# K and V ahead of the queries, FFN products in an earlier group, and reciprocals on ScalarE: a transformer block on eight cores

## The diff under test

Four parts. (1) Keys and values of tiles 0 to 3 are made before the first query product, the second piece of x is loaded ahead of Wq, and Wq comes in two halves, each centred when it is there. (2) Transposes of a query tile come in the slot after the one in which they were. (3) The FFN products of the first group of rows (8 units of 8 matmuls) run in blocks 2 to 9, in group 0 itself, are added to x and stored in scratch; units 0 to 7 then do only their 4 matmuls by Wo in the blocks of group 1. Loads of the FFN operands and weights come earlier. (4) The inverse of a denominator is exp(-ln(d)) on ScalarE in place of a reciprocal on VectorE, and the PSUM pair comes free after the logarithm.

```diff
-UNIT_RUNS = {1: [4, 4, 4], 2: [3, 3, 2, 2, 2], 3: [2, 2, 2, 2, 2, 1, 1]}
+UNIT_RUNS = {1: [2, 1, 1], 2: [3, 3, 2, 2, 2], 3: [2, 2, 2, 2, 2, 1, 1]}
...
+F_BLOCK = {2 + f: f for f in range(8)}
...
-    free.append(("norm", 16))
+    free.append(("ln", 16))
...
 # loads at the start, in the DMA queue's order
-            e.dma_start(out=A3(WQ, [[1024, 8], [1, 1024]]), in_=d_wq[:]).then_inc(wq_ld, 16)
+            e.dma_start(out=A3(XT + 4096, [[512, 8], [1, 512]]), in_=d_xt[1]).then_inc(xt_ld[1], 16)
             e.dma_start(out=A(XR + 1024, 1024), in_=d_xr[1]).then_inc(xr_ld[1], 16)
...
+            for half in range(2):
+                e.dma_start(out=A3(WQ + 512 * half, [[1024, 8], [1, 512]]), in_=d_wq[half]).then_inc(wq_ld[half], 16)
+                if half == 0:
+                    e.dma_start(out=A(XR + 2048, 1024), in_=d_xr[2]).then_inc(xr_ld[2], 16)
+                    e.dma_start(out=A(XO, 1024), in_=d_xo[0]).then_inc(xo_ld[0], 16)
             e.dma_start(out=A(XO + 1024, 1024), in_=d_xo[1]).then_inc(xo_ld[1], 16)
-            e.dma_start(out=A3(XT + 4096, [[512, 8], [1, 512]]), in_=d_xt[1]).then_inc(xt_ld[1], 16)
...
 # loads between the stages
             stored(8)
             load_quad(0)
+            for i in range(2):
+                e.wait_ge(st_x[i], 16 * 3)
+            for t in range(4):
+                e.dma_start(out=A(f_act(t), 1024), in_=s_x[t]).then_inc(fa_ld, 16)
+            store_q(14)
             store_k(31)
+            for i in range(2):
+                e.wait_ge(st_x[i], 16 * 12)
+            e.wait_ge(p_tx, 48)
+            e.wait_ge(p_qb, NO)
+            load_wd(0)
             store_q(15)
             stored(NT)
...
             load_quad(1)
...
+            for t in range(4):
+                e.dma_start(out=A(f_x(t), 1024), in_=d_xo[t]).then_inc(fx_ld, 16)
+            load_wd(1)
             for half in range(2):
-                e.dma_start(out=A3(W + 6144 * half, [[512, 8], [1, 512]]), in_=s_w[half]).then_inc(w_ld, 16)
                 e.dma_start(out=A3(W + 6144 * half + 4096, [[512, 4], [1, 512]]), in_=d_wo[half]).then_inc(w_ld, 16)
...
 # TensorE, first stage
             latents(0)
+            e.wait_ge(wk_ld, 32)
+            keys_values(0)
+            e.wait_ge(c_ld, 48)
+            latents(1)
+            keys_values(1)
+            key_transposes(0)
+            column_means(0)
+            keys_values(2)
+            key_transposes(1)
+            column_means(1)
+            keys_values(3)
+            key_transposes(2)
+            for n in range(NT):
+                c, i = n // 4, n % 4
+                if i == 3 and 1 <= c < 7:
                     latents(c + 1)
+                if n >= 4 and n < NT - 1:
+                    keys_values(n)
+                if n % 2 == 1 and n >= 3:
+                    query_transposes((n - 3) // 2)
+                if n < 2:
+                    e.wait_ge(v_wc, 2 + n)
+                queries(n)
+                if n == NT - 1:
+                    keys_values(n)
+                if n >= 4:
+                    key_transposes(n - 1)
+                if job_in(n - 1) is not None:
+                    quantised_transposes(job_in(n - 1), min(8, max(2, c + 1 + (i == 3))))
+            key_transposes(31)
...
 # TensorE, attention
                 if k >= 3:
                     kind, n = FREE[k - 3]
-                    e.wait_ge(a_e if kind == "exp" else v_nm, n)
+                    e.wait_ge(a_e if kind == "exp" else a_ln, n)
...
+            def ffn_ahead(f, lo, hi):
+
+                half, t = f // 4, f % 4
+                if lo == 0:
+                    if t == 0:
+                        e.wait_ge(wd_ld[half], 16)
+                    if f == 0:
+                        e.wait_ge(fa_ld, 64)
+                    if f:
+                        e.wait_ge(v_f, f)
+                for k in range(lo, hi):
+                    m = mm(bank(7), A(f_act(t) + 128 * k, 128), A(W + 6144 * half + 512 * k, 512),
+                           k == 0, k == 7)
+                if hi == 8:
+                    m.then_inc(p_f, 1)
...
             for b in range(NB):
                 scores(2 * b)
+                if b == 0:
+                    query_transposes(15)
+                    e.wait_ge(v_qe, NO)
+                    e.wait_ge(a_tk, NT)
+                if b in F_BLOCK:
+                    ffn_ahead(F_BLOCK[b], 0, 4)
                 if RUNS[b] is not None:
                     u, lo, hi = RUNS[b]
+                    if u == 0 and lo == 8:
+                        e.wait_ge(v_f, 8)
...
                     unit(u, lo, hi)
                 if DEN_IN[b] is not None:
                     denominators(DEN_IN[b])
+                if b in F_BLOCK:
+                    ffn_ahead(F_BLOCK[b], 4, 8)
                 scores(2 * b + 1)
                 for s in AV_IN[b]:
                     values(s)
...
 # ScalarE, attention
+            def reciprocals(q):
+
+                e.wait_ge(p_den, q + 1)
+                if q:
+                    e.wait_ge(v_nm, q)
+                else:
+                    e.wait_ge(v_xd, 24)
+                e.activation(rcp[:], bank(2 * (DENPAIR[q] % 3)), AF.Ln).then_inc(a_ln, 1)
+                e.wait_ge(a_ln, q + 1)
+                e.activation(rcp[:], rcp[:], AF.Exp, scale=-1.0).then_inc(a_rc, 1)
+
             for s in range(NS):
                 parts = STEPS[s][2]
+                if s % 2 == 1 and DEN_IN[s // 2] is not None:
+                    reciprocals(DEN_IN[s // 2])
...
 # VectorE, first stage
+            for n in range(4):
+                key_sums(n)
+                key_rows(n)
+                stats(n + 1)
+                if n in (1, 2):
+                    centre(n - 1)
+            own_stats(0)
             for n in range(NT + 1):
                 qn = n % 2 == 0 and n >= 2
+                if 4 <= n and n + 1 < NT:
                     stats(n + 1)
                 if qn:
+                    query_sums(n // 2 - 1)
+                if 4 <= n < NT:
+                    key_sums(n)
+                if n % 2 == 1 and n >= 3:
+                    query_copy((n - 3) // 2)
                 t = job_in(n)
                 if t is not None:
                     quant_scale(t)
                     if t + 1 < 24:
                         own_stats(t + 1)
                 if qn:
+                    query_rows(n // 2 - 1)
+                if 4 <= n < NT:
+                    key_rows(n)
                 if t is not None:
+                    quant_rows(t)
+            query_copy(15)
...
 # VectorE, attention
-                e.wait_ge(p_den, q + 1)
-                then(e.reciprocal(rcp[:], bank(2 * (DENPAIR[q] % 3))))
+                e.wait_ge(a_rc, q + 1)
                 e.tensor_tensor(at, at, rcp[:], OP.mult).then_inc(v_nm, 1)
...
+            def ffn_rows(f):
+                half, t = f // 4, f % 4
+                if f == 0:
+                    e.wait_ge(fx_ld, 64)
+                e.wait_ge(p_f, f + 1)
+                fx = A(f_x(t) + 512 * half, 512)
+                e.tensor_tensor(fx, bank(7), fx, OP.add).then_inc(v_f, 1)
```

More of the change, by code:

```diff
@@ L133, in _pairs @@
                 den[DEN_IN[b]] = len(free)
-                free.append(("norm", DEN_IN[b] + 1))
+                free.append(("ln", DEN_IN[b] + 1))
             pair.append(len(free))
@@ L238, in sem @@
             return es.enter_context(nc.semaphore(n))
-        c_ld, wkv_ld, wk_ld, wq_ld = [sem(n) for n in ("c_ld", "wkv_ld", "wk_ld", "wq_ld")]
+        c_ld, m_ld, wkv_ld, wk_ld = [sem(n) for n in ("c_ld", "m_ld", "wkv_ld", "wk_ld")]
+        wq_ld = [sem(f"wq_ld{i}") for i in range(2)]
+        wd_ld = [sem(f"wd_ld{i}") for i in range(2)]
+        fa_ld, fx_ld, st_f = sem("fa_ld"), sem("fx_ld"), [sem(f"st_f{i}") for i in range(2)]
         xt_ld = [sem(f"xt_ld{i}") for i in range(2)]
@@ L321, in store_q, with load_rows, store_v @@
                             in_=A3(QST + 512 * (j % 2), [[128, 4], [1, 128]])).then_inc(st_q[j % 2], 16)
+            def load_rows(n):
+                if n + 3 < NT:
+                    e.wait_ge(v_st, n + 1)
+                    e.dma_start(out=A(XR + 1024 * (n % 3), 1024), in_=d_xr[n + 3]).then_inc(xr_ld[n % 3], 16)
+            def store_v(n):
+                e.wait_ge(a_v, n + 1)
+                e.dma_start(out=s_v[:, :, 128 * n:128 * n + 128],
+                            in_=A3(VST + 512 * (n % 2), [[128, 4], [1, 128]])).then_inc(st_v[n % 2], 16)
+            for n in range(4):
+                load_rows(n)
+                store_v(n)
+                if n:
+                    store_k(n - 1)
             for n in range(NT):
@@ L337, in _ @@
                                 in_=d_xo[m] if kind == "x" else d_fw[m]).then_inc(xo_ld[t % 2], 16)
[L338 to L343, removed]
+                if n >= 4:
+                    store_v(n)
                     store_k(n - 1)
+                if n % 2 == 0 and n >= 4:
+                    store_q(n // 2 - 2)
```

(148 more changed lines are left out.)

198 lines of the change are left out of this document (78 added, 120 removed).

## The computation

```python
x = L0_attn_x                                     # (4, 4096, 1024)
xn = _layernorm(x)
x = x + attn(xn) + ffn(xn)

def attn(x):                                      # H=16, HD=64, LAT=128, ROPE=32
    q = rms_norm((x @ Wq) by heads, q_g)
    kv = x @ Wkv
    k = rms_norm((kv @ Wk) by heads, k_g)         # 32 wide
    v_c = (kv @ Wv) by heads                      # 32 wide
    scores = einsum('bhtr,bhsr->bhts', q[..., :32], k) / sqrt(64)
    probs = softmax(where(causal, -inf, scores))
    return pad(einsum('bhts,bhsd->bhtd', probs, v_c)) @ Wo

def ffn(x):
    xd, wd = dequantised mx_quantize(x), mx_quantize(weight)
    return xd @ wd.T + bias
```

## The kernel as it stood

| | before |
|---|---|
| time, median of 3 runs | 1500.17 us (lowest 1499.42) |
| profiled execution, time | 1501.03 us |
| its slowest core's span | 1499.5 us |
| spans of the 8 cores | 1476.5 to 1499.5 us |
| TensorE busy | 1385.0 us (92%) |
| VectorE busy | 1015.3 us (68%) |
| ScalarE busy | 687.5 us (46%) |
| GpSimd busy | 161.5 us (11%) |

### Its profile

The page is one execution under the profiler, slowest core; times in us unless marked ns, Lnnn a source line. Parts: engine busy times, 40 slices in busy tenths (PEclk is TensorE's granted clock), DMA queues, the critical chain, the costliest instruction groups (busy, mean ns, idle before and its releaser), DMA issues.

```text
span 1499.5 us, 21569 instructions; the slowest of 8 cores (1476.5 to 1499.5 us)
## 1 busy us (share of the span) xinstructions
PE 1385.0 (92%) x7216; PEld 553.9 (37%) x7216; DVE 1015.3 (68%) x901; ACT 687.5 (46%) x945; POOL 161.5 (11%) x100
## 2 busy tenths in 40 slices
PE   5789999989899777999999999999999999999999
PEld 2244444444444433333333333333333323232343
DVE  0746466567567378776678786977897988879610
ACT  0134334334334444444445646555566665656400
POOL 0000000000000133221113020201200202020000
PEclk9888888999999889999999999999999999999999
DMA  9346455556553663032222031140402203010120
GB/s 288 108 119 204 139 185 174 168 191 191 177 171 107 204 232 127 8 106 106 82 86 94 14 128 60 75 144 19 155 8 70 93 18 138 8 37 8 36 84 28
DMA packets 80187, 164.59 MB, mean 110 GB/s; under 512 B 4944, under 2 KB 54352, under 8 KB 75344
## 3 DMA queue, kind: packets, MB, share of 16 engines
q1 hardware_dynamic: 80080, 163.20, 33.5%
HBM read 121.24 MB, written 41.94 MB: 109 GB/s over the span
## 4 chain that ended last, share of the span: by engine, by line
PE 73%; DVE 10%; DMA 7%; issue 4%; ACT 3%; SPq 1%; POOL 1%; DVEq 0%; ACTq 0%; POOLq 0%
PE psB L414 29%; PE psB L415 19%; PE psA L415 13%; PE psA L414 10%; DVE q8buf L867 3%; DMA arena<-xo 3%; DMA arena<-fb 2%; DMA arena<-s_v 2%; POOL arena L916 1%; ACT arena L705 1%; ACT arena L689 1%; DVE arena L868 1%; PE psB L498 1%; DVE arena L738 1%; DVE arena L806 1%
## 5 line engine op out<-in xcount | busy, mean ns | idle before, releaser
L850 DVE TENSOR_TENSOR arena<-arena 128x2048 f32<-128x2048 f32 (+7 forms) x292 | 596.4, 2043 | 102.2 <-ACT arena L705 62.3
L414 PE MATMUL psB<-arena 128*128 128x512 f32 (+1 forms) x1088 | 519.9, 621 | 9.2 <-DMA arena<-wkv 7.6
L415 PE MATMUL psB<-arena 128*32 128x512 f32 (+9 forms) x3456 | 460.8, 540 | 21.1 <-DVE arena L868 9.9
L705 ACT ACTIVATE arena<-psA 128x1024 f32<-128x1024 f32 x344 | 342.2, 1022 | 265.3 <-PE psA L415 142.7
L415 PE MATMUL psA<-arena 32*128 32x512 f32 (+8 forms) x1792 | 326.7, 574 | 26.1 <-DVE arena L868 13.6
L414 PEld LDWEIGHTS psB<-arena 128*128 128x128 f32 x1088 | 204.1, 198 | 300.6 <-issue 299.4
L414 PE MATMUL psA<-arena 128*128 128x512 f32 x496 | 247.2, 655 | 26.7 <-DVE arena L746 8.1
L916 POOL TENSOR_TENSOR arena<-arena 128x512 f32<-128x512 f32 (+1 forms) x80 | 112.8, 1413 | 1196.2 <-ACT arena L705 1185.2
L415 PEld LDWEIGHTS psB<-arena 128*32 128x32 f32 (+1 forms) x3456 | 141.3, 129 | 265.6 <-issue 257.8
L705 ACT ACTIVATE arena<-psB 128x1024 f32<-128x1024 f32 x168 | 171.6, 1021 | 108.2 <-PE psA L415 89.0
L415 PEld LDWEIGHTS psA<-arena 32*128 32x128 f32 (+1 forms) x1792 | 116.5, 185 | 176.6 <-issue 173.6
(11 more groups left out here) (68 smaller groups left out, 564.0 us busy)
## 6 DMA issues: line engine op xcount, KB each, us to landing
arena<-xt SPq DMA_DIRECT2D x8, 2048.0 KB, 11.3
arena<-xr SPq DMA_DIRECT2D x32, 512.0 KB, 6.2
arena<-xo SPq DMA_DIRECT2D x32, 512.0 KB, 6.2
s_v<-arena SPq DMA_DIRECT2D x32, 256.0 KB, 6.0
s_k<-arena SPq DMA_DIRECT2D x32, 256.0 KB, 3.2
s_x<-arena SPq DMA_DIRECT2D x16, 512.0 KB, 3.6
arena<-s_x SPq DMA_DIRECT2D x16, 512.0 KB, 4.8
out<-arena SPq DMA_DIRECT2D x32, 256.0 KB, 2.2
```

The costliest lines, as they stand in the source:

```text
L414: return e.matmul(out, w, x, start=start, stop=stop)
L415: return e.matmul(out, w, x, start=start, stop=stop, skip_group_check=True, tile_position=tp)
L705: e.activation(A(o, 1024), bank(2 * (k % 3), 0, 512) if False else bank3(2 * (k % 3), 0, [[1, 1024]]), AF.Exp).then_inc(a_e, 1)
L850: t = e.tensor_tensor(a3, a3, A3(src + ec, [[512, 4], [1, w]]), OP.add)
```

## Expected

TensorE was taken to bound the projection stage and first attention group. From 1500 us: start 15, query transposes 21, denominators 14, FFN products 14 and clock 18 off gave 1418 us, range 1385 to 1456.

## Timing with the edit

Change in run time: -2.9%.

The changed kernel takes 1459.2 us (median of 4 runs, 1450.4 to 1465.4), against 1499.4 us of the kernel before (median of 3, 1495.4 to 1500.2). The ratio is 0.9712, with a 95% interval of 0.9665 to 0.9759; the two medians alone give 0.973, inside it. It is 40 us faster; forecast were 82.

A forecast was written before the change was run, and what follows sets the result against it.

The forecast's parts named there:

- The start: Start of the kernel: K and V of four tiles run while Wq's halves land, winning 15 of 28.4 idle us.
- The denominators: Attention: logarithm on ScalarE frees PSUM, cutting TensorE's 13.6 + 9.9 us waits for the normalising product; 14 us won.
- The query transposes: Projection stage: a slot later the query rows should be ready, ending TensorE waits of 14.3 + 10.1 us; 21 us won.
- The FFN products in group 0: Attention: 58 us of matmuls move from group 1, filling group 0's idle time; 14 us won, group 1 stays TensorE-bound.
- The granted clock: Projection stage 0.90 to perhaps 0.94, first attention group 0.80 to 0.9; about 18 us won, the least certain term.
- The other side, slower by the key rows on VectorE: Projection slots: K products wait for key rows, 3 us in 28 slots; query and clock gains lost, 1541 us; slower 0.02.

## Review

### Why the prediction was wrong

The forecast was 1418 us, 82 under the kernel before; measured were 40 under. Three steps of the forecast gave next to nothing: the later query transposes (forecast 21 us), the FFN products in an earlier group (14) and the granted clock (18). One gave twice its forecast, and it is the main cause of what was gained: **the inverse of the denominators on ScalarE is worth 27 to 28 us**, forecast 14. Put alone into the kernel before, it took 14.8 us off groups 0 and 1 of attention, 7.0 off group 2 and 6.2 off group 3; undone alone in the changed kernel, it put 15.1, 5.8 and 6.1 us back. The start gave the other 14 us. That half of the forecast came in is partly luck: without the 13 us by which the inverse was sized too small, it would have been a third.

The premise under the first and third of these steps, that TensorE bounds the projection stage, did not hold either, as the points show. That stage runs in slots, one tile of keys and values each; three slots of four also carry a quantisation job, a block of x or of the FFN weight that VectorE scales and rounds together with ScalarE, TensorE transposes and ScalarE copies. Stretches and groups are medians of the eight cores in the profiled execution.

Point by point:

- *The start, forecast 15 us: right.* From the start to the second query tile's rows the median went from 121.2 to 107.2 us. K and V of four tiles now fill time in which Wq lands. No run undoes this part alone; but all kernels that have it take 107 to 109 us there (100 with the shortened jobs below), and the two without it 121 and 122.

- *The denominators, forecast 14 us: the mechanism was right, the size was half.* TensorE waited 23.5 us for the normalising product, and I counted 14 of them, on the reckoning that ScalarE's extra work would hold up the next exp. It did not: after the denominators came a reciprocal of 3.36 us and a product of 0.69 us on VectorE (1.13 on the mean), and TensorE waited for both; the logarithm takes ScalarE 0.60 us, and with it the PSUM pair is free. These are the two chains in the records, of the kernel before and of the changed one (start, duration):

```profile
937.24 3.36 DVE L867 RECIPROCAL q8buf<-psA 128x512 f32<-128x512 f32 x1 [1.13 <-PE psA L415]
940.70 0.69 DVE L868 TENSOR_TENSOR arena<-arena,q8buf 128x512 f32<-128x512 f32 x1
941.54 1.27 PE L415 MATMUL psA<-arena 32*128 32x384 f32 x16 [0.57 <-DVE arena L868]
```

```profile
831.07 0.60 ACT L815 ACTIVATE q8buf<-psA 128x512 f32<-128x512 f32 x1 [1.92 <-PE psA L462]
831.76 0.63 ACT L817 ACTIVATE q8buf<-q8buf 128x512 f32<-128x512 f32 x1
832.30 1.01 ACT L834 ACTIVATE arena<-psA 128x1024 f32<-128x1024 f32 x1
```

  The exp that follows, the third row, starts before the second has ended. The waits do not make up all of the gain: over groups 2 and 3 TensorE was idle 19.5 of 620.0 us in the kernel before (the row below) and 9.3 of 602.0 us in the changed one, so that 10 of these 18 us are idle time and 8 busy time.

```profile
790.00:1410.00 620.00, 600.48 (x4037) 198.18 (x4032) 514.31 (x257) 380.61 (x400) 89.11 (x50) 0.99 0.19 67
```

  Whether the earlier release of the PSUM pair did it, or that VectorE has the reciprocals off its hands, was not tried apart. No table is loaded between ln and exp: each trace has one table load, of 1.28 us, in the whole span. The Trainium skill says the same in "ScalarE: Activation LUTs", section "Table sets: the hidden batching unit": one set holds both exp and ln, so that going from one to the other costs no load. This trace agrees.

- *The query transposes, forecast 21 us: wrong, this is the step that failed most.* I took the wait off the sum because the instruction that waited moved behind the rows it needs. But the wait was not that instruction's: the whole stretch from the second to the fourteenth query tile gained 3.6 us, and with the transposes alone put back the kernel took 1459.8 and 1460.5 us, as the changed one. TensorE's waits in the projection stage were 38 us on core 4 of the kernel before, for the query rows in the main; 41 in the changed kernel, for key rows and for the copies of a job; and 36, for the query rows again, with the transposes put back. With VectorE's key rows made ahead of the job the stretch grew by 21 us; with the latents moved later as well it was 327.6 us, 3 less than the changed kernel's. What holds the stage is VectorE's chain in the slots that carry a job. With about 1 to 2 us less VectorE work in a job, all else unchanged, the waits fell from 41 to 24 us, and the stretch from 330.9 to 313.5 us. The changed kernel's busy time in four slots in a row shows it, with the slot that has no job in third place:

```profile
221.50:233.60 12.10, 12.10 (x37) 6.33 (x38) 10.16 (x17) 3.91 (x9) 0.00 (x0) 0.86 0.68 234
233.60:247.20 13.60, 10.09 (x35) 5.05 (x33) 10.28 (x21) 7.56 (x19) 0.00 (x0) 0.98 0.52 155
247.20:265.80 18.60, 18.60 (x52) 9.06 (x53) 5.26 (x12) 3.25 (x9) 0.00 (x0) 0.93 0.40 127
265.80:277.80 12.00, 9.21 (x26) 4.15 (x25) 8.95 (x17) 6.62 (x17) 0.00 (x0) 0.98 0.80 251
```

  VectorE (the third busy time) works 75 to 84% of a slot with a job, 10.3 of 13.6 us in the second, and 5.3 of 18.6 in the one without: 63% on the average of the stage. The average hid it from the forecast. The Trainium skill has advice for this in "Perfetto Trace Analysis", section "Optimizing Scalar/DVE Operations": where VectorE or ScalarE is not saturated and still causes bubbles on other engines, breaking up its instructions may let work be completed sooner. The first half agrees with these rows; breaking them up was not tried.

- *The FFN products in group 0, forecast 14 us: wrong, it is zero as far as these runs can tell.* Groups 0 and 1 together take 277.3 us with the products in group 0, and 277.4 with them back in group 1 and all else as changed. They did fill group 0: 58 us of matmuls lengthened it by only 36 (83.1 to 118.9), which is 22 won, more than forecast. But group 1 became shorter by 36 as well and not by 58 (194.3 to 158.7). With them, group 1 had 0.4 idle us in 193; without them, 12.0 in 158.5, waiting for masks, exp and sums, and TensorE's busy time fell by 46 us and not by 58; why by no more is not shown. I had said that group 1 would keep enough TensorE work to stay bound by it. That was the assumption that fell: the same filler was already filling such gaps where it stood, and only changed place.

- *The granted clock, forecast 18 us: wrong.* By its own two steps (0.90 to 0.94, 0.80 to 0.9) it would have been 15.3 + 7.2 = 22.5 us. The larger mistake is that I took a higher clock for time won. In the projection stretch, the slowest core of the kernel before and another core of the same execution:

```profile
126.60:466.00 339.40, 315.31 (x868) 153.03 (x866) 207.15 (x379) 129.76 (x300) 0.00 (x0) 0.90 0.56 175
117.80:451.00 333.20, 297.95 (x864) 148.21 (x864) 206.99 (x378) 128.57 (x300) 0.00 (x0) 0.95 0.58 175
```

  At 0.95 TensorE is busy 17 us less and idle 11 us more, and the stretch is only 6 us shorter. The clock of that slowest core did rise in the changed kernel, to 0.96, but the median of the stretch gained 3.6 us, whatever the cause. In group 0 the clock rose as well (0.78 with the FFN products back in group 1, 0.91 with them in group 0), in the same stretch that won nothing in sum.

- *A loss that was not forecast, about 2 us.* TensorE waits 11.2 us for the first loads of attention where it waited about 4; ahead of them a wait of 4.6 us for the last query rows is gone. The stretch to the first exp is 2.1 us longer. K and V of the last tile now come behind its query product, so their stores and the first loads, which stand behind them in the DMA queue, come later; no run tests that this is the cause, and with the shortened jobs, in the same order, the stretch is no longer than before (45.4 us).

- *The other side, slower by the key rows on VectorE* (3 us in each of 28 slots, forecast at 1541 us in all), named a wait that did come: TensorE now waits for key rows, up to 3.2 us at a time. But it does so in 7 slots, 20 us together, and in place of the query rows, not on top of them.

What stays open: which link of the job chain sets the pace, VectorE's own work or the turns between it and ScalarE (with the shortened jobs 24 us of waits remain, most for ScalarE's copies), and whether the transposes' slot is worth a few us, which the spread of that stage hides.

### What to carry to other kernels

A wait that ends at one line is not that line's to give back: before counting it as a gain, look for the next instruction of the waiting engine that needs the same chain, and see whether that chain is busy there, by slot and not on average. Moving filler work into an idle stretch wins only if the stretch that it leaves stays full without it; count both sides. And a short operation between an engine and the buffer that it needs next can be worth more than the wait that the profile puts down to it, 27 us for 23.5 here: the 3.4 us reciprocal went to an engine with slack, and the buffer came free after its first read.

### What was not expected of the hardware

Taking a wait away made the kernel slower: with VectorE's key rows made ahead of a quantisation job, TensorE no longer waited for them, but the waits for ScalarE's copies grew from 16 to 20 us to 30 to 41, and the projection stretch took 351.8 us instead of 330.9.

A core's granted clock said little about its time in that stage. With the latents also moved later, cores 2 and 6 of one execution, over the same stretch of the same code:

```profile
106.40:437.00 330.60, 314.45 (x864) 151.98 (x864) 207.79 (x379) 125.22 (x300) 0.00 (x0) 0.89 0.63 177
106.50:428.80 322.30, 289.87 (x864) 141.37 (x864) 207.78 (x380) 124.64 (x300) 0.00 (x0) 0.97 0.59 180
```

The lower clock cost TensorE 25 us of busy time and the core 8, because TensorE was idle 16 us there and 32 at the higher clock. Why cores of one execution differ in clock is not shown.

And single runs of that stage spread as much as most of its edits changed it: the same code took 327 to 346 us over the cores of one profiled execution, while group 2 took 266.2 us on nearly every core of every kernel with the inverse on ScalarE.
